# Expert slots of 128 rows, filled by gathers through token lists

### Which function is being tuned?

```python
h = emb_table[x] + pe                                  # 2 x 2048 tokens, 256 wide
h = h + attention(layernorm(h))                        # 16 heads, windows of 3 x 128 keys
# mixture of experts: 8 experts, 2 per token, 256 -> 1024 -> 256
g = softmax(x2 @ Wg + bg); w, idx = top_k(g, 2); w = w / (sum(w) + 1e-8)
for e in range(8):
    y = gelu(x2 @ W1[e] + b1[e]) @ W2[e] + b2[e]       # x2 = layernorm(h)
    output = output + y * combine_w[..., e:e + 1]      # 0 for experts not chosen
h = h + output
```

### What does the change do?

The rows of x2 go once each, in token order, into a table in DRAM (`x_rows`), and only entries of 8 bytes (token number, weight) are scattered into the experts' lists, which are filled with pointers to an empty row beforehand. The slot table is computed at the head of the experts' block, and `plan` with its block and its stores is gone. A slot has 128 rows and there are 71 of them, in rings of four. Per slot, SyncE loads the 128 list entries, VectorE copies the row numbers, and GpSimd gathers the rows with an indirect transfer, four slots ahead; the weight of a row comes straight from the list.

```diff
-SLOT = 2 * P
-REGION = TOKENS + SLOT
+SLOT = P
+HALVES = SLOT // P
+REGION = TOKENS
 SLOTS = TOPK * TOKENS // SLOT + E - 1
...
-    x_lists = dram("x_lists", (E * REGION, XW), I32)
+    x_rows = dram("x_rows", (TOKENS + SLOT, 2 * D), F16)
+    lists = dram("lists", (LISTED, 2), I32)
...
                 for dst, src in ((iota_e[:], iota8), (base[:, 0, :], region_base), (b1_col[:], b1),
-                                 (token_no[:], token_of)):
+                                 (token_no[:], token_of), (slot_no[:], slot_iota.to_broadcast([P, SLOTS])),
+                                 (up_to[:].rearrange("p a b -> p (a b)"), upto.to_broadcast([P, E * E])),
+                                 (lists, list_start)):
                     sp.dma_start(dst, src).then_inc(s_small, 16)
...
+            def store_x(i, u):
+                t = i * RING + u
+                wait(sp, s_xlo, t + 1)
+                sp.dma_start(k.x_rows[bass.ds(t * P, P), :], x2[:, u, :]).then_inc(s_xo[u], 16)
...
-                    g_.indirect_dma_start(k.x_lists, bass.IndirectOffsetOnAxis(pos_t[:, u, c:c + 1], 0), xrow[:, u, :], None)\
+                    g_.indirect_dma_start(k.lists, bass.IndirectOffsetOnAxis(pos_t[:, u, c:c + 1], 0), entry[:, u, c, :], None)\
                       .then_inc(s_sc1[u], 16)
...
-def plan(k):
...
         @block.sync
         def _(sp):
             def load(i, u):
-                row = entry(sp, 1, i * 2 + u)
-
-                wait(sp, s_m[u], i * 4)
-                sp.dma_start(xin[:, u, :, :], k.x_lists[bass.ds(row, SLOT), :].rearrange("(h p) n -> p h n", p=P))\
-                  .then_inc(s_x[u], 16)
+                s = i * RING + u
+                row = slot_entry(sp, 1, s)
+                wait(sp, s_list[u], i * 16)
+                sp.dma_start(listed[:, bass.ds(s, 1), :, :].rearrange("p o h w -> p (o h) w"),
+                             k.lists[bass.ds(row, SLOT), :].rearrange("(h p) w -> p h w", p=P)).then_inc(s_list[u], 16)
...
+            def gather(i, u):
+                s = i * RING + u
+                held(pool, k.s_passed, (s_src, s + 1), (s_tr, s - RING + 1))
+                for h in parts:
+                    nc.gpsimd.indirect_dma_start(xin[:, u, h, :], None, k.x_rows, bass.IndirectOffsetOnAxis(src_row[:, u, h:h + 1], 0))\
+                      .then_inc(s_x[u], 16)
+
             def add(i, u):
-                for h in two:
-
-                    earlier = (s_yo[u], i * 32 + 16) if h else (s_yo[1 - u], (i + u) * 32)
-                    held(pool, k.s_passed, (s_yc[u], i * 2 + h + 1), earlier)
-                    nc.gpsimd.indirect_dma_start(k.out, bass.IndirectOffsetOnAxis(token[:, u, h:h + 1], 0), y[:, u, h, :], None,
-                                                 compute_op=ALU.add).then_inc(s_yo[u], 16)
...
+                s = i * RING + u
+                for h in parts:
+
+                    held(pool, k.s_passed, (s_yc, s * HALVES + h + 1), (s_yo[(u + 1) % 2], (i * 2 + (u + 1) // 2) * MOVED))
+                    nc.gpsimd.indirect_dma_start(k.out, bass.IndirectOffsetOnAxis(dst_row[:, u, h:h + 1], 0), y[:, u, h, :], None,
+                                                 compute_op=ALU.add).then_inc(s_yo[u % 2], 16)
+
+            for u in range(RING):
+                gather(0, u)
+            over_slots_ahead(pool, add, gather)
...
+            nc.scalar.activation(warm[:], k.minus_half[:], ACT.Gelu_apprx_tanh)
+            act.wait_ge(s_tab, N_TABLE)
             x_copy(0, 0)
             over_slots(act, step)
...
+            def targets(i, u):
+                s = i * RING + u
+                wait(dve, s_yo[u % 2], (i * 2 + u // 2 - 1) * MOVED)
+                v_.tensor_copy(dst_row[:, u, :].unsqueeze(1), listed[:, bass.ds(s, 1), :, 0]).then_inc(s_dst, 1)
+
+            def sources(i, u):
+                s = i * RING + u
+                dve.wait_ge(s_list[u], (i + 1) * 16)
+                wait(dve, s_x[u], i * MOVED)
+                v_.tensor_copy(src_row[:, u, :].unsqueeze(1), listed[:, bass.ds(s, 1), :, 0]).then_inc(s_src, 1)
...
             def hidden(i, u, e):
-
-                pe.wait_ge(s_xT[u], i + 1)
+                s = i * RING + u
+                pe.wait_ge(s_xT, s + 1)
                 for f in range(FC):
-                    if f % 2 == 0 and not is_first(i, u):
-                        j, v = before(i, u)
-                        wait(pe, s_g[v], j * FC + f + 2)
-                    ps = psum[:, 2 + f // 2, (f % 2) * SLOT:(f % 2 + 1) * SLOT]
+                    if f % PER_BANK == 0:
+                        wait(pe, s_g, (s - 4 // HB) * FC + f + PER_BANK)
+                    bank, at = hidden_bank(u, f)
+                    ps = psum[:, bank, at:at + SLOT]
                     for c in range(DC):
                         for wl, xl in ((0, 0), (0, 1), (1, 0)):
                             last = nc.tensor.matmul(ps, k.w1_16[:, bass.ds(e * (DC * 2 * F) + ((c * 2 + wl) * F + f * P), P)],
-                                                    xT[:, u, xl * DC + c, :], start=(c == 0 and wl == 0 and xl == 0),
+                                                    xT[:, u % 2, xl * DC + c, :], start=(c == 0 and wl == 0 and xl == 0),
                                                     stop=(c == DC - 1 and wl == 1))
...
             def step(i, u):
-                hidden(i, u, entry(pe, 0, i * 2 + u))
+                hidden(i, u, slot_entry(pe, 0, i * RING + u))
                 if not is_last(i, u):
                     transpose(*after(i, u))
                 if not is_first(i, u):
-                    outputs(*before(i, u), entry(pe, 0, i * 2 + u - 1))
-
+                    outputs(*before(i, u), slot_entry(pe, 0, i * RING + u - 1))
```

More of the change, by code:

```diff
@@ L333, in _ @@
                         pool.dma_start(v_rows[blk * P:(blk + 1) * P, :], zero32[:]).then_inc(s_pad, 16)
-                pool.wait_ge(s_pad, 12 * 16)
+                for h in range(HALVES):
+                    pool.dma_start(out[TOKENS + h * P:TOKENS + (h + 1) * P, :], zero32[:, 0:D]).then_inc(s_pad, 16)
+                    pool.dma_start(x_rows[TOKENS + h * P:TOKENS + (h + 1) * P, :], zero32[:, 0:D].bitcast(F16)).then_inc(s_pad, 16)
+                pool.wait_ge(s_pad, (12 + 2 * HALVES) * 16)
             @block.scalar
@@ L526, in __init__ @@
         self.out = out
-        self.part_col = part_col
         self.psum = psum
@@ L532, in __init__ @@
         self.sem = sem
-        self.slot_expert = slot_expert
-        self.slot_iota = slot_iota
+        self.slot_no = slot_no
+        self.lists = lists
+        self.up_to = up_to
         self.slot_tab = slot_tab
@@ L580, in held @@
     eng.sem_inc(s_passed, 1)
-def halves(rows, u, start, end):
-    return rows[:, u, start // 2:end // 2].bitcast(F16)
 def wait(eng, semaphore, value):
@@ L659, in attend @@
         s_po = sem("output_bank_zeroed")
-        s_tok = sem("token_number_copied")
+        s_xo = [sem(f"x2_stored{u}") for u in range(RING)]
         block = ph.enter_context(nc.Block())
@@ L764, in _ @@
                 store(TILES // RING - 1, u)
+            for u in range(1, RING):
+                store_x(TILES // RING - 1, u)
             sp.wait_ge(s_h2o, TILES * 16)
+            for u in range(RING):
+                sp.wait_ge(s_xo[u], TILES // RING * 16)
         @block.gpsimd
@@ L779, in x_lo @@
                 wait(pool, s_xhi, t + 1)
-                g_.tensor_tensor(halves(xrow, u, D, 2 * D), xs2[:], halves(xrow, u, 0, D), ALU.subtract).then_inc(s_xlo, 1)
+                g_.tensor_tensor(x2[:, u, D:2 * D], xs2[:], x2[:, u, 0:D], ALU.subtract).then_inc(s_xlo, 1)
             def scatter(i, u, t, experts=(0, 1)):
[L784 to L787, removed]
+                held(pool, k.s_passed, (s_pos, t + 1))
                 for c in experts:
-                    g_.indirect_dma_start(k.x_lists, bass.IndirectOffsetOnAxis(pos_t[:, u, c:c + 1], 0), xrow[:, u, :], None)\
+                    g_.indirect_dma_start(k.lists, bass.IndirectOffsetOnAxis(pos_t[:, u, c:c + 1], 0), entry[:, u, c, :], None)\
                       .then_inc(s_sc1[u], 16)
@@ L835, in x_hi @@
                 wait(act, s_ln, t * 3 + 3)
-                wait(act, s_sc1[u], i * TOPK * 16)
-                a_.copy(halves(xrow, u, 0, D), xs2[:]).then_inc(s_xhi, 1)
+                wait(act, s_xo[u], i * 16)
+                wait(act, s_xtr, t - RING + 1)
+                a_.copy(x2[:, u, 0:D], xs2[:]).then_inc(s_xhi, 1)
             def att_copy(t):
@@ L1169, in x_transpose @@
                 for c in range(2 * DC):
-                    last = nc.tensor.transpose(psum16[:, 7, c * P:(c + 1) * P], halves(xrow, u, c * P, (c + 1) * P), ident16[:])
+                    last = nc.tensor.transpose(psum16[:, 7, c * P:(c + 1) * P], x2[:, u, c * P:(c + 1) * P], ident16[:])
                 last.then_inc(s_xtr, 1)
@@ L1237, in _ @@
                 rank(TILES - RING + u)
[L1240 to L1288, removed]
@@ L1291, in plan @@
-def plan(k):
```

(247 more changed lines are left out.)

94 lines of the change are left out of this document (49 added, 45 removed).

### What did one profiled run look like?

One profiled execution on the slowest core, in us unless ns is written; L12 is line 12 of the kernel. 1 busy time (PEld: TensorE's weight loads), 2 busy tenths in 40 slices (PEclk: granted clock), 3 DMA queues, 4 the chain that ended last, 5 costly groups with the idle time before them and its releaser, 6 DMA issues. The chain is left out here.

```text
span 1283.4 us, 34537 instructions
## 1 busy us (share of the span) xinstructions
PE 1061.0 (83%) x9912; PEld 746.8 (58%) x9913; DVE 782.5 (61%) x2792; ACT 540.5 (42%) x966; POOL 514.2 (40%) x880
## 2 busy tenths in 40 slices
PE   1778747999998989899899920999999999999992
PEld 0333322555555555555555610888888888888782
DVE  6677756678876777777678642454445445544541
ACT  2545531555554545555455610434334333433330
POOL 6433421455555555555456730122232222222222
PEclk9886875999999999999899955999999999999996
DMA  6677873344443434444344113122223222322222
GB/s 210 208 260 257 279 218 101 91 105 117 115 110 96 114 95 115 116 111 111 91 112 108 61 42 125 26 46 45 43 44 49 45 41 45 49 45 41 45 38 25
DMA packets 146109, 128.21 MB, mean 100 GB/s; under 512 B 39785, under 2 KB 140265, under 8 KB 145900
## 3 DMA queue, kind: packets, MB, share of 16 engines
q1 hardware_dynamic: 129740, 103.31, 28.8%
q0 software_dynamic: 16288, 24.03, 10.1%
HBM read 83.83 MB, written 43.32 MB: 99 GB/s over the span
## 5 line engine op out<-in xcount | busy, mean ns | idle before, releaser
L900 DVE CUSTOM_DVE_ANT_0 junk<-psum,masks 128x384 bf16<-128x384 f32 x512 | 276.9, 550 | 74.3 <-PE psum L1109 68.2
L861 ACT ACTIVATE probs<-psum 128x768 f32<-128x768 f32 x256 | 207.2, 810 | 231.9 <-PE psum L1123 229.7
L1414 POOL DMA_INDIRECT out<-y,token x78 | 124.6, 1598 | 374.0 <-DVE y L1456 248.1
L1433 ACT ACTIVATE gel<-psum,b_col 128x256 f32<-128x256 f32 x312 | 130.7, 470 | 276.5 <-PE psum L1515 276.5
L1529 PE MATMUL psum<-w,h 128*128 x1872 | 210.9, 273 | 11.2 <-issue 11.1
L1135 PE MATMUL psum<-probs,vs 128*17 128x128 f32 x3072 | 216.7, 277 | 3.3 <-POOL probs L799 2.6
L1515 PE MATMUL psum<-xT_e,w 128*128 128x256 f16 x1872 | 213.0, 274 | 2.8 <-ACT xT_e L1426 2.8
L1109 PE MATMUL psum<-ks,qz 112*128 112x384 f16 x512 | 150.7, 345 | 65.0 <-DVE mT L905 23.5
L1529 PEld LDWEIGHTS psum<-w,h 128*128 128x128 f16 x1872 | 180.0, 98 | 37.6 <-issue 16.9
L797 POOL TENSOR_SCALAR_AFFINE_SELECT probs<-probs 128x256 f32<-128x256 f32 x256 | 108.2, 423 | 227.9 <-ACT probs L861 224.7
L1515 PEld LDWEIGHTS psum<-xT_e,w 128*128 x1872 | 184.1, 98 | 25.4 <-issue 3.2
(11 more groups left out here) (159 smaller groups left out, 1200.4 us busy)
## 6 DMA issues: line engine op xcount, KB each, us to landing
w_in<-w SPq DMA_DIRECT2D x32, 512.0 KB, 5.8
vs<-v_rows SPq DMA_DIRECT2D x32, 408.0 KB
ks<-k_stack SPq DMA_DIRECT2D x64, 192.0 KB
xin<-x_lists SPq DMA_DIRECT2D x39, 260.0 KB, 2.6
ks<-k_stack SPq DMA_DIRECT2D x64, 96.0 KB
v_rows<-v_t SPq DMA_DIRECT2D x8, 544.0 KB, 5.4
pe_xs<-pe_tab SPq DMA_DIRECT2D x32, 128.0 KB, 5.1
h_rows<-h_t SPq DMA_DIRECT2D x32, 128.0 KB, 4.3
```

The lines of the kernel that those rows point to most:

```text
L861: a_.activation(probs[:, p % 4, :, :, :].rearrange("p j a t -> p (j a t)"), flat_pt(p), ACT.Exp, scale=SCALE).then_inc(s_exp, 1)
L900: v_.tensor_tensor_reduce(out=junk[:, s % 2, :], in0=psum[:, s % 2, 0:3 * P], in1=masks[:, r, :], scale=1.0, scalar=-3.0e38, op0=ALU.add, ...
L1414: nc.gpsimd.indirect_dma_start(k.out, bass.IndirectOffsetOnAxis(token[:, u, h:h + 1], 0), y[:, u, h, :], None, compute_op=ALU.add).then_in ...
L1433: nc.scalar.activation(gel[:, u, f, :], psum[:, 2 + f // 2, (f % 2) * SLOT:(f % 2 + 1) * SLOT], ACT.Gelu_apprx_tanh, bias=k.b1_col[:, bass ...
```

### How fast was the old version?

| what | value |
|---|---|
| time, median of 3 runs | 1288.67 us |
| span of the profiled execution | 1283.4 us |
| time of the profiled execution itself | not given apart from the three runs (1288.1 to 1291.13 us) |
| TensorE matmul busy | 1061.0 us (83%) |
| VectorE busy | 782.5 us (61%) |
| ScalarE busy | 540.5 us (42%) |
| GpSimd busy | 514.2 us (40%) |
| busy of TensorE / VectorE / ScalarE / GpSimd, 880 to 920 us (in the experts' loop) | 38.67 / 19.93 / 15.40 / 9.55 of 40 us |
| granted TensorE clock in that stretch | 1.00 |
| output adds by indirect transfer | 78, mean 1598 ns on GpSimd |
| loads of 256 rows | 39, 260 KB each |

### What did the forecast say?

TensorE was taken to need almost all of the experts' block, with GpSimd's add chain as long. Slots, head and tail summed to 1288.7 - 27 - 7 - 13 = 1242 us, 8 times in 10 between 1212 and 1280.

### What happened to the run time?

New time over old: 1.0886, so slower.

The kernel after takes 1403.52 us (1400.8 to 1404.54), the kernel before beside it 1288.38 us: a ratio of 1.0886, 95% interval [1.0867, 1.0906]. It is 115 us slower.

What follows compares the result with a forecast made beforehand.

Steps and rivals of the forecast that it cites:

- The step that failed: Hidden layer of a slot: 48 matmuls of 128 columns take about 2.75 us, priced from transposes about 57 ns apart.
- The second term, mis-sized: TensorE's register loads and waits in each slot: 0.4 us of a slot of about 6.1 us.
- The other terms of a slot: TensorE per slot: 48 hidden matmuls about 2.75 us, four transposes 0.25 us, output matmuls 2.7 us.
- The strongest way to the other side: Hidden layer: register-addressed narrow matmuls follow at 98 ns, 4.7 us per slot, about 1380 us; any slowdown had chance 0.12.
- The adds into the output on GpSimd: Add chain per slot: one add in place of two, 4.5 us, no longer sets the pace.
- The head and the tail: First hidden matmul about 7 us earlier; after TensorE's end one add leaves about 9 us of 22.5, 13 less.

### Why was the prediction wrong?

The kernel became 115 us slower (1288.4 to 1403.5 us) where 47 us of gain were forecast. The main cause: with 128 rows per slot the hidden layer's matmuls last less than the register operations that work out their weights' addresses, so TensorE's sequencer, which does these operations, paces them, 86.2 ns apart in place of 56. With nothing changed but these weights read at a fixed address (always the first expert's, so the choice of the expert is left out) the kernel took 1237.9 us, 166 us less: 103 us by the pace itself, as worked out below, the rest by the waits that it had brought along.

- **The step that failed** in the forecast was the price of a hidden matmul of 128 columns. It was read from the transposes, 128 columns each with its own weight load, 57 ns apart, and gave 2.75 us for 48. The transposes were a good measure of TensorE and a bad one of this loop: their addresses are fixed, while the hidden weights' come from the slot's expert, with 32 register operations in 48 matmuls. Measured: 4.2 us from the first hidden matmul to the transposes. With the fixed address 56.0 ns and 2.7 us came out, as forecast, so the matmul was priced rightly and the register work in front of it was left out. That is 48 x 30.2 ns = 1.45 us per slot, 103 us in 71 slots.
- **The second term, mis-sized**, was 0.4 us per slot for register loads and waits. TensorE's sequencer loads the number of the slot's expert twice per slot, before the hidden layer and before the outputs. A slot took 8.33 us, and 5.55 us when the register addresses of the weights and these loads were taken from TensorE; of the 2.78 us between, 1.45 are the hidden matmuls, so 1.33 us, 94 us in 71 slots, is everything else. Where the sequencer ran ahead of the matmuls, such a load (0.31 us in its records, and some register operations behind it) was hidden; in the changed kernel it was itself the limit and had no lead, and each load showed as idle time. With the hidden address fixed and both loads kept, more than half of this idle time went on its own: the outputs came 0.08 us behind the matmul before them in place of 0.78, and the slot fell by 2.37 us, not by 1.45. The other terms of a slot, hidden matmuls at a fixed address, transposes and outputs, were forecast at 5.7 us and measured 5.55.
- **Why the slots of 256 rows hid it**: 256 columns take 109 ns, more than the 86 ns that the addresses need per matmul. The same register operations per slot were there, and with the changed kernel at 256 rows TensorE still had no idle time. Halving the rows halved the work per operation, and 71 slots in place of 39 nearly doubled the operations.
- **The strongest way to the other side that the forecast named**, narrow matmuls whose weights lie at a register's address at the pace of a weight load of 98 ns, about 1380 us, came near the measured time with the right place and the wrong mechanism: with fixed addresses weight loads of 98 ns overlap and the matmuls are 56 ns apart; the register operations set the pace. It was given too small a chance, though the kernel's text showed the register in every hidden weight's address.
- **The adds into the output on GpSimd**: that their chain would no longer set the pace was right. With the changed kernel at slots of 256 rows a slot takes 10.88 us (11.68 before) with TensorE never idle, and the second add of a slot starts 0.30 us after the first has left GpSimd, because within one expert's slot no token stands twice and the new code no longer waits there.
- **The head and the tail**: 7 and 13 us of gain were forecast, 4.7 and 10.1 came. From the last list position, the end of the attention, to the first hidden matmul it was 10.0 us less, but the attention ended 5.3 us later, where no change was assumed. The three variants of the changed kernel show this delay too (6.0 to 7.0 us). Part of it is there before the attention starts: by one trace of each kernel its first matmul comes at 191.8 us in place of 189.3 (190.7 to 192.1 in the variants). So 2.5 of the 5.3 us arise in the first block, which the change gave three more transfers to wait for and the zeroing of the empty rows; whether these are the cause was not tried, and where the rest arises stays open.
- **The rest of the change was good**: with slots of 256 rows and all else as in the change the time is 1242.2 us against 1290.1 us for the kernel before, a ratio of 0.9634. The loss came in with the smaller slots, and through the register work: with slots of 128 rows and no register addresses or expert's numbers on TensorE (which leaves out the choice of the expert) the kernel took 1209.3 us, less than with 256 rows.

The Trainium skill, in "TensorE: Matmul & The Clock Gate", section "Back-to-back issue gap", gives about 56 ns between isolated matmuls of 128 columns and about 81 ns for a sustained stream of pairs of weight load and matmul. Here the sustained pairs of the hidden layer at fixed addresses ran 56.0 ns apart at a granted clock of 1.00, so the larger figure is no bound of the pairs in this kernel; that the register-addressed pairs came out at 86.2 ns, near it, is not explained by the pairs.

### What carries over to other kernels?

A duration taken from one loop prices another only if the instructions around it are alike: before work is cut into smaller pieces, count what the sequencer does per piece (address arithmetic, register loads, waits) and compare that with the new, shorter piece. Here 32 register operations were free behind 109 ns matmuls and set the pace behind 56 ns ones. When the idle time of the limiting engine is "issue", or is laid to an engine that finished long ago, look at the sequencer's own records, and try a fixed address in place of the computed one: it is a one-line experiment.

### What did the runs show of the hardware?

- TensorE sustains a weight load and a matmul of 128 columns every 56 ns at the full clock in the hidden layers of a whole loop; with a register operation in front of two weight loads in three it is 86.2 ns. A register operation is recorded at 46 ns, the weight load behind it starts 95 ns after the operation's start, and the next operation mostly 124 ns after it.
- Register operations cost twice here: they slow the matmuls, and they take the lead that would hide the loads of the expert's number. Taking away the hidden layer's alone gave 2.37 us per slot, 1.45 of it in the matmuls.
- A busy share of 0.89 hid a third of the pace: between 900 and 1180 us TensorE of the kernel after counts as busy for 248 of 280 us with 2546 matmuls, and with fixed addresses the same stretch held 3863. A matmul is recorded for 226 ns, longer than the 56 or 86 ns to the next, so a stream that starts late still looks closed.
